# Two-layer Sobel and normalisation kernel: staged statistics moved four steps, order changed at the turn of images

## The chip, the cores and the metric

The kernel runs on one core of one Trainium2 chip. The metric is the device time of one execution in microseconds (us). The engines are TensorE (PE; PEld is its weight load), VectorE (DVE), ScalarE (ACT), GpSimd (POOL) and SyncE (SP), which here issues every DMA.

## The reference

```
def _gn(v):   # 32 groups over 64 channels: two channels share a mean and a variance
    ...
    return ((g - m) / jnp.sqrt(s + 1e-5)).reshape(v.shape)

x = x + sobel(_gn(x))        # sobel: sqrt(gx*gx + gy*gy + 1e-8), 3x3, zero padding, per channel
y = relu(_gn(x)) + 0.1
x = x + exp(einsum('bihw,ij->bjhw', log(y), E)) + bias
```

The input is 16 images of 64 channels of 256 by 256 float32 numbers. Both layers need the mean and variance of a whole image before they can work on any of it.

## The kernel before

The 128 partitions hold 64 channels of the upper half of an image and the same 64 of the lower half. An image lies in the on-chip tile `image` as 32 chunks (0 to 31) of 4 rows, 1024 numbers per partition each; two chunks make a pair, the unit of a load or store of 1 MB. One image is worked on at a time, while the next one is loaded piece by piece, because `image` is used again in place.

**Phase A** (first layer) has a step for each chunk, numbered as the chunk. POOL adds neighbouring rows (L243, `pair_rows`). In step k DVE forms a difference of chunk k-1 (`p_difference`, L360/L361/L364), the box sums of chunk k (`boxes`, L345), adds the root of chunk k-3 to the image (`add_root`, L375) and sums squares of chunk k-1 (`add_squares`, L370). PE makes the other difference from the box sums (`q_difference`, L613 to L623) and a part of the sum of squares (L633); ACT squares both (L514, L518), takes the root (L523), and squares the result with a running sum (L528). `add_squares` of a chunk waits for ACT's square (L518) of what PE made of that chunk.

**Phase B** (second layer) goes over the 32 chunks again: POOL clamps (L250), ACT takes the logarithm two chunks at a time (L566), PE multiplies by the mixing matrix (L650), ACT takes the exponential two chunks at a time (L570; the last two one by one, L562), and DVE adds the result to the image (`add_exp`, L441), called **add k** below. The four parts of PSUM are used in turn, so PE's product of chunk k waits for add k-4.

**Statistics of the next image.** DVE takes them in `bn_stats` passes of 512 columns, two to a chunk, in this order. Chunks 12 to 19 are loaded early into the buffer `late` and are read there in phase A, one pass per step (`stage_stats`, L383, steps 8 to 23). Then SP loads chunks 24 to 31 into the same buffer, and their statistics stand at the start of phase B (L296, `bn<-late`). Chunks 20 to 23 come into the box tile and are read after adds 1, 3, 5 and 7. Chunks 0 to 11 are loaded into `image` once the finished chunk has been stored, and their passes (`early_stats`) follow add k at k = 11, 12, 14, 15, 17 and so on to 27.

**SP's queue** is in order. In phase B it stores pairs, waits for each store to land, and loads the next image's pair in its place; at the end it copies chunks 24 to 31 from `late` into `image` as places come free, waits for those copies (`late_in`), and then issues the two 2 MB loads of the staged chunks 12 to 19 (the wait `stage_loaded` in L382 is for both). After the last staged pass it issues the loads of chunks 24 to 31 (`late_loaded`), then the halo rows, then the box tile's load.

**The turn of images.** `x_aggregate` (L304, L305) joins the passes, `x_square` (L310) finishes the pair of sums, PE averages over the groups (`group`, L643), and `x_group` (L316 to L326) makes mean and scale. They stand after adds 28, 29 and 30. After `group` PE runs passes whose result nobody reads (`warm`, L640; two of them here, five and three at the other change of phase). ACT's `pad` writes the image's mean into border columns and rows once the mean is there, and loads the table of the root. Step 0 of the next image then begins with `boxes` and `top` (L345, L332, L334), which wait for the pads by count.

The semaphore `padded` counts the five pads in order; `boxes` of chunks 0 and 1 waits for the fourth and fifth, `top` for the fourth.

Of the kernel before, what the change touches and what calls it, by code (L numbers as in the profile page):

```python
# [9 lines left out]
P = 128  # L10
ROWS = 4
BANK = 512
# [6 lines left out]
def build(nc, x, exp_param, bias, eye, neg_eye, group_mean, out):  # L19
    W = 256  # L20
    N = ROWS * W
    IMAGES, PAIRS, _, _ = x.shape
    C = P // 2
    CH = 2 * PAIRS
    HALF = CH * ROWS
# [2 lines left out]
    BROWS = BANK // W  # L28
    LATE = 8
    RING = 4  # L30
    EARLY = CH - LATE
    BOXED = EARLY - RING
    FRONT = BOXED - LATE
    LAG = LATE + RING
    LN_BUFS = 4
    FLT_MAX = 3.4028234e38

    WARM_A, WARM_Y, WARM_B = 2, 5, 3
    assert 2 * C == P and HALF % (2 * ROWS) == 0 and BANK % W == 0 and EARLY % 4 == 0 and LATE % GROUP == 0
    assert FRONT % 4 == 0 and LAG + 3 * FRONT // 2 + 2 <= CH and BN == 2  # L40

    with ExitStack() as ctx:
# [9 lines left out]
        image = sb("image", [P, (HALF + 2) * W])  # L52
# [6 lines left out]
        plus = sb("plus", [P, P])  # L59
# [9 lines left out]
        gx = sb("gx", [P, 2])  # L69
        sx = sb("sx", [P, 4])  # L70
# [9 lines left out]
        psum = [psum_pair[z // 2][:, z % 2 * N:(z % 2 + 1) * N] for z in range(4)]  # L80

        p_buf = work
        top_pair = work[1][:, 0:W + 2].rearrange("p (r w) -> p r w", r=1)
# [21 lines left out]
        padded = sem("padded")  # L105
# [21 lines left out]
        PADS = 5  # L127
# [163 lines left out]
        def _(dve):  # L291
# [7 lines left out]
            def x_aggregate(n):  # L299

                s = n * X_STATS
                dve.wait_ge(bn_done, n * CH + CH)

                v.memset(sx[:, 2:3], 0.0)  # L304
                v.bn_aggr(aggr[:], bn[:]).then_inc(x_stat, 1)  # L305

            def x_square(n):

                dve.wait_ge(x_stat, n * X_STATS + 1)
                v.tensor_scalar(aggr[:, 1:2], aggr[:, 0:1], aggr[:, 0:1], aggr[:, 1:2], ALU.mult, ALU.add).then_inc(x_stat, 1)  # L310
# [26 lines left out]
            def boxes(n, k, u, z):  # L337
                dve.wait_ge(pairs_done, n * CH + k + 1)
                if isinstance(k, int) and k < 2:
                    dve.wait_ge(padded, n * PADS + PADS - 1 + k)  # L340
                if not (isinstance(k, int) and k < RING):
                    dve.wait_ge(carry_used, n * CH + k - RING + 2)
                    dve.wait_ge(p_ready, n * CH + k - RING + 2)
                r = z * ROWS
                v.tensor_tensor(box[:, r:r + ROWS], pair_sum[:, u, :, 0:W + 1], pair_sum[:, u, :, 1:W + 2],  # L345
                                ALU.add).then_inc(box_done, 1)
# [31 lines left out]
            def phase_a(n, more):  # L378
                def stage_stats(i, odd):
                    if more:  # L380
                        if not odd:
                            dve.wait_ge(stage_loaded, n * LATE_LOADED + LATE_LOADED)  # L382
                        i = v.bn_stats(bn[:, bass.ds(FRONT * (BN * STAT) + i * STAT, STAT)], late[:, bass.ds(i * BANK, BANK)])  # L383
                        if odd:
                            i.then_inc(bn_done, 1)

                for k in range(4):
                    if k > 0:
                        p_difference(n, k - 1, k - 1)
                    boxes(n, k, k % 2, k)  # L390
                    if k == 0:
                        top(n)
                    if k == 3:
                        add_root(n, 0, 0)
                    if k > 0:
                        add_squares(n, k - 1, k - 1)

                def step(k, j):
                    p_difference(n, k - 1, (j + 3) % 4)
                    boxes(n, k, j % 2, j)  # L400
                    add_root(n, k - 3, (j + 1) % 4)
                    add_squares(n, k - 1, (j + 3) % 4)

                for j in range(4):
                    step(4 + j, j)
                with dve.Fori(0, LATE // 2) as t:
                    for j in range(4):
                        step(4 * t + 8 + j, j)
                        stage_stats(4 * t + j, j % 2)
                with dve.Fori(2 + LATE // 2, CH // 4) as t:  # L410
                    for j in range(4):
                        step(4 * t + j, j)
                p_difference(n, CH - 1, 3)
                add_root(n, CH - 3, 1)
                add_squares(n, CH - 1, 3)
                add_root(n, CH - 2, 2)
                add_root(n, CH - 1, 3)
# [25 lines left out]
            def phase_b(n, more):  # L443
                def late_stats(j):

                    if more:
                        if j == 0:
                            dve.wait_ge(late_loaded, n * LATE_LOADED + LATE_LOADED)
                        if j == LATE:
                            dve.wait_ge(boxed_loaded, n * 16 + 16)  # L450
                        if j < LATE:
                            chunk_stats(EARLY + j, late, j * N)
                        else:
                            chunk_stats(BOXED + j - LATE, box_flat, (j - LATE) * N)

                y_stats(n, late_stats)
                for j in range(1, LATE):
                    late_stats(j)

                def early_stats(k):  # L460
                    if more:
                        if k % 2 == 0:
                            dve.wait_ge(chunk_in[k // 2 % 2], n * PAIR_IN + (16 * (k // 4) + FIRST_IN[k // 2 % 2] + 16))
                        chunk_stats(k, image, k * N + W)

                for k in range(CH):
                    add_exp(n, k, k % 4)
                    if k % 2 == 1 and k < 2 * RING:
                        late_stats(LATE + k // 2)
                    for j in range(FRONT):  # L470
                        if LAG - 1 + 3 * j // 2 == k:
                            early_stats(j)
                    if more and k == CH - 4:
                        x_aggregate(n + 1)
                    if more and k == CH - 3:
                        x_square(n + 1)
                    if more and k == CH - 2:
                        x_group(n + 1)

            for first, signal, landed, step in first_loads():  # L480
# [14 lines left out]
        def _(act):  # L495
            a = nc.scalar

            def pad(n, first):

                act.wait_ge(x_stat, n * X_STATS + 4)  # L500
                a.copy(image[0:C, 0:W], gx[0:C, 0:1].broadcast_to([C, W])).then_inc(padded, 1)
                a.copy(image[C:P, (HALF + 1) * W:(HALF + 2) * W], gx[C:P, 0:1].broadcast_to([C, W])).then_inc(padded, 1)
                a.copy(top_pair[:, 0, 0:W + 2:W + 1], sx[:, 0:1].broadcast_to([P, 2])).then_inc(padded, 1)
                for u in range(2):
                    if not first:
                        act.wait_ge(mixed, n * CH - 1 + u)
                    a.copy(pair_flat[:, u, 0:ROWS * (W + 2)].rearrange("p (r w) -> p r w", w=W + 2)[:, :, 0:W + 2:W + 1],  # L507
                           sx[:, 0:1].broadcast_to([P, 2 * ROWS]).rearrange("p (r c) -> p r c", c=2)).then_inc(padded, 1)
                    if u == 0:
                        a.preload_act_table_set("sqrt_and_others")  # L510

            def square_p(n, k, u):
                act.wait_ge(p_ready, n * CH + k + 1)
# [88 lines left out]
        def _(pe):  # L602
# [34 lines left out]
            def warm(count, z):  # L637

                for _ in range(count):
                    nc.tensor.matmul(psum[z][:, 0:BANK], plus[:], image[:, W:W + BANK], start=True, stop=True)  # L640

            def group(src, signal):
                nc.tensor.matmul(psum[0][:, 0:2], grp[:], src[:], start=True, stop=True).then_inc(signal, 1)  # L643
# [11 lines left out]
            with pe.Fori(0, IMAGES) as n:  # L655
                pe.wait_ge(x_stat, n * X_STATS + 2)
                group(aggr, x_grouped)
                warm(WARM_A, 1)
                q_difference(n, 0, 0)
                for k in range(1, 4):  # L660
                    q_difference(n, k, k)
                    sum_squares(n, k - 1, k - 1)
                with pe.Fori(0, CH // 4 - 1) as t:
                    for j in range(4):
                        k = 4 * t + 4 + j
                        q_difference(n, k, j)
                        sum_squares(n, k - 1, (j + 3) % 4)
                sum_squares(n, CH - 1, 3)
                pe.wait_ge(y_squared, n * CH + CH - 3)
                warm(WARM_Y, 0)  # L670
                pe.wait_ge(y_stat, n * Y_STATS + 3)
                group(my, y_grouped)
                warm(WARM_B, 1)
                for k in range(4):
                    mix_channels(n, k, k)
                with pe.Fori(0, CH // 4 - 1) as t:
                    for j in range(4):
                        mix_channels(n, 4 * t + 4 + j, j)
# [30 lines left out]
```

## Time and profile before

| | us |
|---|---|
| median of 3 runs | 3764.01 |
| lowest and highest run | 3741.50 and 3768.36 |
| the profiled execution | 3785.92 |
| span from its first to its last instruction | 3784.1 |
| DVE busy in the span | 3471.6 |
| PE, ACT, POOL busy | 3474.8, 3233.2, 2212.9 |

The profile is of one execution of its own, 22 us above the median of the others. Its span leaves out 1.8 us before and after. "Busy" counts the time in which an engine carries out instructions; PE's includes the time in which a pipelined matmul drains.

### The profile page before, as it was taken

The page shows a single profiled execution, that of the slowest core. Times are in us where ns is not written, and L with a number is a line of the kernel's source. Part 1 is how long each engine was busy: PE and PEld are TensorE (multiplying, and loading weights), DVE is VectorE, ACT ScalarE, POOL GpSimd, SP SyncE. Part 2 cuts the span into 40 slices and gives each one's busy share as a digit, 9 for nine tenths or more (in the row PEclk, how much of TensorE's full clock was granted, in tenths as well). Part 3 has the DMA queues.
Part 4 walks back from the last instruction along what each step waited for, and adds up shares of the span by engine and source line. Part 5 has one row for each costly group of instructions (what it writes and reads, how often), then busy time and mean ns, then how long its engine had stood idle before and what let it go on. Part 6 is the DMA issues. An engine that isn't in the chain of part 4 may idle for free.

```text
span 3784.1 us, 37517 instructions
## 1 busy us (share of the span) xinstructions
PE 3474.8 (92%) x7808; PEld 1437.2 (38%) x7808; DVE 3471.6 (92%) x4560; ACT 3233.2 (85%) x3265; POOL 2212.9 (58%) x1032
## 2 busy tenths in 40 slices
PE   4998989999898998999989989899999999989998
PEld 1433334343343333433334333343333433334343
DVE  8998989999898998999989989899998999989995
ACT  3987978889798897988979889798897988979898
POOL 3746556475565655656556565565655656556574
PEclk9999999999999999999999999999999999999999
DMA  5174391734718247182561815618156191551904
GB/s 226 44 265 158 126 341 44 299 123 173 294 46 320 101 190 277 67 317 84 210 257 68 319 80 214 253 68 336 65 228 238 68 355 70 223 218 69 353 0 178
DMA packets 97330, 696.68 MB, mean 184 GB/s; under 512 B 10144, under 2 KB 12576, under 8 KB 12576
## 3 DMA queue, kind: packets, MB, share of 16 engines
q1 hardware_dynamic: 97312, 696.52, 47.9%
q14 instruction: 17, 0.14, 0.0%
q8 instruction: 1, 0.02, 0.0%
HBM read 365.13 MB, written 268.44 MB: 167 GB/s over the span
## 4 chain that ended last, share of the span: by engine, by line
DVE 31%; DMA 29%; issue 12%; ACT 8%; PE 8%; POOL 7%; DVEq 2%; SPq 2%; ACTq 0%; POOLq 0%
DMA out<-image 22%; DVE box L345 10%; DVE image L375 8%; POOL pair_sum L243 5%; PE psum L650 5%; DVE work_pair L364 4%; DMA late<-x 4%; DVE bn L383 2%; ACT work_pair L566 2%; DVE work_pair L361 2%; DVE psum L370 2%; DMA image<-late 2%; PE psum L613 1%; DMA image<-x 1%; ACT pair_sum L566 1%
## 5 line engine op out<-in xcount | busy, mean ns | idle before, releaser
L243 POOL TENSOR_TENSOR pair_sum<-image 128x1024 f32<-128x1024 f32 x512 | 1643.2, 3211 | 960.9 <-DVE work_pair L364 492.5
L613 PE MATMUL psum<-box,plus 128*128 128x512 f32 x2048 | 1124.2, 631 | 127.6 <-DVE box L345 111.2
L623 PE MATMUL psum<-box,minus 128*128 128x512 f32 x1792 | 928.2, 599 | 0.0
L514 ACT ACTIVATE work_pair<-work_pair 128x1024 f32<-128x1024 f32 x512 | 541.0, 1057 | 340.6 <-DVE work_pair L361 175.0
L441 DVE TENSOR_TENSOR image<-psum,image 128x1024 f32<-128x1024 f32 x512 | 610.1, 1214 | 85.2 <-ACT psum L570 84.9
L375 DVE SCALAR_TENSOR_TENSOR image<-psum,bias_sb,image 128x1024 f32 (+1 forms) x512 | 654.1, 1278 | 21.1 <-ACT psum L523 21.1
L613 PEld LDWEIGHTS psum<-box,plus 128*128 128x128 f32 x2048 | 358.1, 193 | 719.5 <-issue 665.4
L345 DVE TENSOR_TENSOR box<-pair_sum 128x1028 f32<-128x1028 f32 x512 | 625.5, 1222 | 1.7 <-ACT pair_sum L507 1.7
L523 ACT ACTIVATE psum<-psum,eps_sobel,sx 128x1024 f32<-128x1024 f32 x512 | 590.8, 1154 | 0.0
L528 ACT ACTIVATE psum<-image,sx 128x1024 f32 (+1 forms) x512 | 566.5, 1107 | 3.2 <-DVE image L375 3.2
L518 ACT ACTIVATE psum<-psum 128x1024 f32<-128x1024 f32 x512 | 515.1, 1006 | 46.6 <-PE psum L623 46.6
L364 DVE TENSOR_TENSOR work_pair<-box 128x1024 f32<-128x1024 f32 x384 | 530.8, 1382 | 0.0
L633 PE MATMUL psum<-work_pair,plus 128*128 128x512 f32 x1024 | 524.5, 594 | 5.3 <-ACT psum L518 5.3
L250 POOL TENSOR_SCALAR work_pair<-image,sy 128x1024 f32<-128x1024 f32 x256 | 284.7, 1114 | 401.1 <-DVE sy L432 232.0
L623 PEld LDWEIGHTS psum<-box,minus 128*128 128x128 f32 x1792 | 346.4, 193 | 443.0 <-issue 443.0
L650 PE MATMUL psum<-pair_sum,mix 128*128 128x512 f32 x1024 | 474.5, 606 | 32.3 <-ACT pair_sum L566 32.3
L650 PE MATMUL psum<-work_pair,mix 128*128 128x512 f32 x1024 | 474.3, 606 | 20.8 <-ACT work_pair L566 10.4
L570 ACT ACTIVATE psum<-psum 128x2048 f32<-128x2048 f32 x240 | 446.8, 1862 | 10.4 <-PE psum L650 2.5
L370 DVE TENSOR_TENSOR psum<-psum,work_pair 128x512 f32<-128x512 f32 x512 | 355.7, 695 | 87.8 <-ACT psum L518 87.8
L250 POOL TENSOR_SCALAR pair_sum<-image,sy 128x1024 f32<-128x1024 f32 x256 | 284.8, 1114 | 194.6 <-PE psum L650 194.6
L650 PEld LDWEIGHTS psum<-pair_sum,mix 128*128 128x128 f32 x1024 | 182.6, 189 | 324.1 <-issue 162.2
L650 PEld LDWEIGHTS psum<-work_pair,mix 128*128 128x128 f32 x1024 | 182.6, 189 | 312.4 <-issue 162.2
(65 smaller groups left out, 2442.7 us busy)
## 6 DMA issues: line engine op xcount, KB each, us to landing
out<-image SPq DMA_DIRECT2D x256, 1024.0 KB, 9.5
image<-x SPq DMA_DIRECT2D x180, 1024.0 KB, 8.6
late<-x SPq DMA_DIRECT2D x60, 2048.0 KB, 9.9
image<-late SPq DMA_DIRECT2D x60, 1024.0 KB
box<-x SPq DMA_DIRECT2D x15, 2048.0 KB, 7.6
image<-x SPq DMA_DIRECT2D x8, 2048.0 KB, 11.0
image<-x SPq DMA_DIRECT2D x32, 64.0 KB, 2.6
plus<-eye SPq DMA_DIRECT2D x1, 64.0 KB, 14.3
```

Of the source, the lines that this page charges most:

```text
L243: nc.gpsimd.tensor_tensor(pair_sum[:, u, :, 1:W + 1], rows3(k), rows3(k, ahead=1), ALU.add).then_inc(pairs_done, 1)
L250: nc.gpsimd.tensor_scalar(logs[k % LN_BUFS], image[:, k * N + W:(k + 1) * N + W], FLT_MAX, sy[:, 4:5], ALU.min, ALU.max).then_inc(clamped, 1)
L345: v.tensor_tensor(box[:, r:r + ROWS], pair_sum[:, u, :, 0:W + 1], pair_sum[:, u, :, 1:W + 2], ALU.add).then_inc(box_done, 1)
L364: v.tensor_tensor(dst, box[:, r - 1:r + ROWS - 1, 1:W + 1], box[:, r:r + ROWS, 0:W], ALU.subtract).then_inc(p_ready, 1)
L375: v.scalar_tensor_tensor(out=rows(k), in0=psum[z], scalar=bias_sb[:, 0:1], in1=rows(k), op0=ALU.add, op1=ALU.add, accum_out=y_sum[:, bass. ...
L441: v.tensor_tensor(rows(k), psum[z], rows(k), ALU.add).then_inc(final, 1)
L514: a.activation(p_buf[u], p_buf[u], ACT.Square)
L523: a.activation(psum[z], psum[z], ACT.Sqrt, bias=eps_sobel[:, 0:1], scale=sx[:, 3:4]).then_inc(rooted, 1)
L528: a.activation(psum[z], rows(k), ACT.Square, bias=sx[:, 1:2], accum_out=y_sq[:, bass.ds(k, 1)]).then_inc(y_squared, 1)
L613: nc.tensor.matmul(dst, plus[:], box[:, r:r + BROWS, 1:W + 1], start=True, stop=False)
L623: i = nc.tensor.matmul(dst, minus[:], box[:, r - 1:r - 1 + BROWS, 0:W], start=False, stop=True)
L650: i = nc.tensor.matmul(psum[u][:, b * BANK:(b + 1) * BANK], mix[:], logs[u][:, b * BANK:(b + 1) * BANK], start=True, stop=True)
```

## The change

The staged passes move from steps 8 to 23 to steps 12 to 27; the steps before them become a loop, and the four behind them are written out. At the turn the early passes follow adds 8, 9, 11, 12 and so on to 24, three adds sooner; `x_aggregate` follows add 26, `x_square` add 28, `x_group` add 29. ACT's pads come in another order, those that `boxes` waits for first, the table load last, with the counts that are waited for changed to match. Four passes of `warm` run at the turn in place of two, and all `warm` passes write the upper bank of their part of PSUM.

```diff
--- before.py
+++ after.py
@@ -28,6 +28,7 @@
     BROWS = BANK // W
     LATE = 8
     RING = 4
+    STAGE = 12
     EARLY = CH - LATE
     BOXED = EARLY - RING
     FRONT = BOXED - LATE
@@ -35,7 +36,7 @@
     LN_BUFS = 4
     FLT_MAX = 3.4028234e38
 
-    WARM_A, WARM_Y, WARM_B = 2, 5, 3
+    WARM_A, WARM_Y, WARM_B = 4, 5, 3
     assert 2 * C == P and HALF % (2 * ROWS) == 0 and BANK % W == 0 and EARLY % 4 == 0 and LATE % GROUP == 0
     assert FRONT % 4 == 0 and LAG + 3 * FRONT // 2 + 2 <= CH and BN == 2
 
@@ -337,7 +338,7 @@
             def boxes(n, k, u, z):
                 dve.wait_ge(pairs_done, n * CH + k + 1)
                 if isinstance(k, int) and k < 2:
-                    dve.wait_ge(padded, n * PADS + PADS - 1 + k)
+                    dve.wait_ge(padded, n * PADS + 1 + k)
                 if not (isinstance(k, int) and k < RING):
                     dve.wait_ge(carry_used, n * CH + k - RING + 2)
                     dve.wait_ge(p_ready, n * CH + k - RING + 2)
@@ -401,15 +402,15 @@
                     add_root(n, k - 3, (j + 1) % 4)
                     add_squares(n, k - 1, (j + 3) % 4)
 
-                for j in range(4):
-                    step(4 + j, j)
+                with dve.Fori(1, STAGE // 4) as t:
+                    for j in range(4):
+                        step(4 * t + j, j)
                 with dve.Fori(0, LATE // 2) as t:
                     for j in range(4):
-                        step(4 * t + 8 + j, j)
+                        step(4 * t + STAGE + j, j)
                         stage_stats(4 * t + j, j % 2)
-                with dve.Fori(2 + LATE // 2, CH // 4) as t:
-                    for j in range(4):
-                        step(4 * t + j, j)
+                for k in range(STAGE + 2 * LATE, CH):
+                    step(k, k % 4)
                 p_difference(n, CH - 1, 3)
                 add_root(n, CH - 3, 1)
                 add_squares(n, CH - 1, 3)
@@ -468,13 +469,13 @@
                     if k % 2 == 1 and k < 2 * RING:
                         late_stats(LATE + k // 2)
                     for j in range(FRONT):
-                        if LAG - 1 + 3 * j // 2 == k:
+                        if LAG - 4 + 3 * j // 2 == k:
                             early_stats(j)
+                    if more and k == CH - 6:
+                        x_aggregate(n + 1)
                     if more and k == CH - 4:
-                        x_aggregate(n + 1)
+                        x_square(n + 1)
                     if more and k == CH - 3:
-                        x_square(n + 1)
-                    if more and k == CH - 2:
                         x_group(n + 1)
 
             for first, signal, landed, step in first_loads():
@@ -498,16 +499,15 @@
             def pad(n, first):
 
                 act.wait_ge(x_stat, n * X_STATS + 4)
-                a.copy(image[0:C, 0:W], gx[0:C, 0:1].broadcast_to([C, W])).then_inc(padded, 1)
-                a.copy(image[C:P, (HALF + 1) * W:(HALF + 2) * W], gx[C:P, 0:1].broadcast_to([C, W])).then_inc(padded, 1)
-                a.copy(top_pair[:, 0, 0:W + 2:W + 1], sx[:, 0:1].broadcast_to([P, 2])).then_inc(padded, 1)
                 for u in range(2):
                     if not first:
                         act.wait_ge(mixed, n * CH - 1 + u)
                     a.copy(pair_flat[:, u, 0:ROWS * (W + 2)].rearrange("p (r w) -> p r w", w=W + 2)[:, :, 0:W + 2:W + 1],
                            sx[:, 0:1].broadcast_to([P, 2 * ROWS]).rearrange("p (r c) -> p r c", c=2)).then_inc(padded, 1)
-                    if u == 0:
-                        a.preload_act_table_set("sqrt_and_others")
+                a.copy(image[0:C, 0:W], gx[0:C, 0:1].broadcast_to([C, W])).then_inc(padded, 1)
+                a.copy(top_pair[:, 0, 0:W + 2:W + 1], sx[:, 0:1].broadcast_to([P, 2])).then_inc(padded, 1)
+                a.copy(image[C:P, (HALF + 1) * W:(HALF + 2) * W], gx[C:P, 0:1].broadcast_to([C, W])).then_inc(padded, 1)
+                a.preload_act_table_set("sqrt_and_others")
 
             def square_p(n, k, u):
                 act.wait_ge(p_ready, n * CH + k + 1)
@@ -637,7 +637,7 @@
             def warm(count, z):
 
                 for _ in range(count):
-                    nc.tensor.matmul(psum[z][:, 0:BANK], plus[:], image[:, W:W + BANK], start=True, stop=True)
+                    nc.tensor.matmul(psum[z][:, BANK:2 * BANK], plus[:], image[:, W:W + BANK], start=True, stop=True)
 
             def group(src, signal):
                 nc.tensor.matmul(psum[0][:, 0:2], grp[:], src[:], start=True, stop=True).then_inc(signal, 1)
@@ -655,7 +655,7 @@
             with pe.Fori(0, IMAGES) as n:
                 pe.wait_ge(x_stat, n * X_STATS + 2)
                 group(aggr, x_grouped)
-                warm(WARM_A, 1)
+                warm(WARM_A, 0)
                 q_difference(n, 0, 0)
                 for k in range(1, 4):
                     q_difference(n, k, k)
```

## Rows read from the trace of the kernel before

The images are counted from 1; the fifth one's phase A begins at 978.7 us.

**Rows 1.** The page's first part: busy us (share of the span) and instructions.
```profile
PE 3474.8 (92%) x7808; PEld 1437.2 (38%) x7808; DVE 3471.6 (92%) x4560; ACT 3233.2 (85%) x3265; POOL 2212.9 (58%) x1032
```

**Rows 2.** DVE's waits, whole span: us in total, times, longest us.
```profile
DVE psum L370 <- ACT psum L518: 87.8, 61, 3.5
DVE bn L383 <- DMA late<-x: 87.0, 13, 8.7
```

**Rows 3.** DVE's timeline, fifth image, phase A: start us, us, instruction, [idle before].
```profile
1004.56 1.57 DVE L364 TENSOR_TENSOR work_pair<-box 128x1024 f32<-128x1024 f32 x1
...
1008.99 1.58 DVE L364 TENSOR_TENSOR work_pair<-box 128x1024 f32<-128x1024 f32 x1
...
1025.03 0.69 DVE L383 BATCH_NORM_STATS2 bn<-late  x1 [7.06 <-DMA late<-x]
...
1034.80 0.70 DVE L370 TENSOR_TENSOR psum<-psum,work_pair 128x512 f32<-128x512 f32 x1 [0.88 <-ACT psum L518]
...
1096.92 1.22 DVE L364 TENSOR_TENSOR work_pair<-box 128x1024 f32<-128x1024 f32 x1
```

**Rows 4.** DVE's waits in phase A of the fourth image, which had no DMA wait.
```profile
DVE psum L370 <- ACT psum L518: 4.2, 3, 2.5
```

**Rows 5.** The same wait after the first and after the last turn.
```profile
DVE psum L370 <- ACT psum L518: 1.6, 1, 1.6
...
DVE psum L370 <- ACT psum L518: 3.5, 1, 3.5
```

**Rows 6.** The chain that ended last, fifth image: start us, us, piece.
```profile
1012.83 11.95 DMA late<-x
```

**Rows 7.** DMA issued at 1097.6 to 1098.5: count, size, us to landing.
```profile
late<-x SPq DMA_DIRECT2D x1, 2048.0 KB, 12.0
```

**Rows 8.** DVE's timeline, fifth image, end of phase A and inside phase B.
```profile
1140.24 1.27 DVE L296 BATCH_NORM_STATS2 bn<-late 128x6 f32<-128x512 f32 x2
...
1166.72 2.36 DVE L441 TENSOR_TENSOR image<-psum,image 128x1024 f32<-128x1024 f32 x2 [0.30 <-ACT psum L570]
1170.65 2.36 DVE L441 TENSOR_TENSOR image<-psum,image 128x1024 f32<-128x1024 f32 x2 [1.57 <-ACT psum L570]
1172.92 1.28 DVE L296 BATCH_NORM_STATS2 bn<-image 128x6 f32<-128x512 f32 x2
1174.50 1.22 DVE L441 TENSOR_TENSOR image<-psum,image 128x1024 f32<-128x1024 f32 x1 [0.31 <-ACT psum L570]
...
1178.43 1.23 DVE L441 TENSOR_TENSOR image<-psum,image 128x1024 f32<-128x1024 f32 x1 [0.38 <-ACT psum L570]
```

**Rows 9.** Second image: add 0, the second pair's load and its time to landing.
```profile
453.97 2.35 DVE L441 TENSOR_TENSOR image<-psum,image 128x1024 f32<-128x1024 f32 x2
...
465.09 0.35 SPq L156 DMA_DIRECT2D image<-x  x1
...
image<-x SPq DMA_DIRECT2D x1, 1024.0 KB, 9.8
```

**Rows 10.** DVE's timeline around the turn to the fifth image.
```profile
978.74 1.22 DVE L345 TENSOR_TENSOR box<-pair_sum 128x1028 f32<-128x1028 f32 x1
...
986.49 0.70 DVE L370 TENSOR_TENSOR psum<-psum,work_pair 128x512 f32<-128x512 f32 x1 [3.26 <-ACT psum L518]
```

**Rows 11.** The other engines' timeline at that turn.
```profile
970.79 4.65 POOL L243 TENSOR_TENSOR pair_sum<-image 128x1024 f32<-128x1024 f32 x2 [5.00 <-PE psum L650]
...
975.79 1.96 PE L640 MATMUL psum<-image,plus 128*128 128x512 f32 x4
...
978.07 1.28 ACT L510 ACT_TABLE_LOAD   x1
...
980.01 1.40 PE L613 MATMUL psum<-box,plus 128*128 128x512 f32 x2 [2.26 <-DVE box L345]
```

**Rows 12.** Stretches after the first and the fourth turn: busy us, granted clock, DMA.
```profile
281.00:285.00 4.00, 3.44 (x11) 1.82 (x10) 3.88 (x6) 1.33 (x3) 1.12 (x1) 1.00 1.00 360
...
981.00:984.00 3.00, 3.00 (x7) 1.93 (x6) 2.22 (x3) 1.06 (x1) 1.84 (x1) 0.50 1.00 410
```

## The prediction, made before the change was run

> **What bounds the kernel now.** I read the page's first part, then DVE's list of waits, then DVE's timeline image by image, because the list of busy times doesn't tell the two leading engines apart: PE and DVE both stand at 92% [rows 1], but PE's figure holds the draining of pipelined matmuls, while DVE's timeline has hardly a gap. So DVE sets the pace, and the question is which of its waits the change reaches. The list has two large ones: 87.0 us for `late<-x`, the staged chunks, 13 times, and 87.8 us for ACT's square, 61 times [rows 2]. The reader should see in the timeline that the first is one wait at the first staged pass of phase A (7.06 us in the fifth image), with a second, small one behind it (0.88), where ACT and PE start again from a standstill [rows 3].
>
> The 61 waits split up by counting. An image without a DMA wait has three of them in phase A, 4.2 us in all, 2.5 of that at the step after the turn [rows 4]. Three in each of 16 images are 48; the 13 left over belong to the 13 DMA waits. The wait after the turn is 1.6 us in its shortest case and 3.5 in its longest [rows 5]; over the 15 turns it sums to 39.0, a mean of 2.60, and with the first image, which has 1.6 too, to 40.6. The two others make (4.2 - 2.5) x 16, some 28. So 87.8 - 40.6 - 28 = 19 us are the echo of the DMA wait, and that wait costs 87 + 19 = **106 us** in this execution.
>
> **Part 1: the staged passes four steps later.** The pass and its 16 steps remain; only the place changes. A step without a pass takes 1008.99 - 1004.56 = 4.43 us [rows 3], so the first pass is wanted 4 x 4.43 = 17.7 us later. The longest wait was 8.7 us [rows 2], which leaves 9.0 us. The loads themselves took 11.95 us of the chain in the fifth image [rows 6], and their start doesn't follow DVE: they stand in SP's queue behind the phase B chain of stores, loads and copies. If the turn below brings DVE ahead by up to 3.9 us (1.9 in phase B and 2.0 of the wait behind it at the most), 5 us of margin remain. So all 106 us go; what comes late next is nothing on DMA.
>
> The price is at the other end. The buffer `late` is free four steps later, and behind it SP issues the two loads of chunks 24 to 31, then halos and box rows. In the fifth image the last staged pass ended at 1096.9, where L364 begins [rows 3]; the first pass that needs the new contents was at 1140.24 [rows 8]. Those 43.3 us become 43.3 - 17.7 = 25.6. The second load landed 12.0 us after its issue [rows 7], about 13 after the buffer was free, so 12 us of cover remain, and the queue entries behind it (halos, box rows) wait for work of later steps in any case. Cost nothing; without the cover it would be 15 us of total for each us that the load comes too late. Loop in place of written-out steps and the reverse: both kinds run at the same 4.4 us, no cost.
>
> **Part 2: early passes three adds sooner.** Phase B is paced by ACT in its first half and by DVE in its second. After add 9 DVE waits 1.57 us because that pair of adds has no pass between; there are 0.31 and 0.38 before adds 12 and 14, and hardly anything after that [rows 8]. The passes brought forward fill these 2.3 us and are then missing from the DVE-bound end. I count it out with an add at 1.13 (half of the 2.27 from 1170.65 to 1172.92), a two-pass chunk at 1.19 (1.28 less the 0.09 by which neighbours overlap: two adds of 2.36 take 2.27) and ACT's pair of exponentials every 3.93 us (1166.72 to 1170.65): from add 8, DVE waits some 0.3 us each at adds 14, 20 and 26 for ACT, and reaches `boxes` of the next image about 2.0 us sooner. PE's products then follow their adds by a tenth of a us in some places, so I take **1.9 us** per turn, 15 x 1.9 = 28.5; the ends are 0 and 2.3 (35).
>
> The passes now need their loads sooner. The tightest is the second pair: its chunk 2 is wanted after add 11, which by the same count ends 15.45 (add 0 to add 8, as in the fifth image) + 4 x 1.13 + 2 x 1.19 = 22.4 us after add 0 begins. In the image where that load was latest, it was issued 11.1 us after add 0 and took 9.8 [rows 9]: 20.9, so 1.4 us to spare. A wait of DVE there would hold the adds, and so the stores, and so the next loads. POOL, which counts passes before it begins the next image, was released by the mix, not by them [rows 11], and starts no sooner for it.
>
> **Part 3: the turn.** Aggregate, square and group mean move between adds: the same instructions, no DVE time won or lost. `x_group` now stands one add behind `x_square`, and PE must first finish its last product of the mix; by the count PE's mean is there 0.1 to 0.2 us before DVE asks. Adds 30 and 31 and `boxes` stand behind that wait. Taken as 0, with 0.5 x 15 = 7.5 as the upper bound.
>
> What the earlier mean changes is PE's idle time before the first product of the new image. Now the two passes run 1.96 us from 975.79, and PE then waits 2.26 us for the box sums [rows 11]. It finds the clock falling: the granted clock is 0.50 at 981 to 984 [rows 12], half of 2.4 GHz, and `add_squares` waits 3.26 us [rows 10]. After the first turn the clock was 1.00 throughout, and the same wait was 1.6 [rows 5, 12]. In the new order mix, mean and four passes follow without a break: four passes are 2 x 1.72 + 0.24 = 3.7 us, and end some 1.4 us before the box sums by my count. PE goes from 3.7 us of work into 1.4 of rest instead of from 2.0 into 2.26. I take the clock to hold: 15 x (2.60 - 1.57) = **15.4 us**; from below the bound is 0. If the clock were already half during the passes, they would take 6.9 us and hold the first product by some 2 us, 30 us over all; but it was 1.00 while the two ran, so this stays a bound. In the first image the passes start cold: about 1 us lost there and about 1 won by the pads.
>
> The pads' new order costs nothing: the pad that `boxes` needs comes first, and the table load of 1.28 us [rows 11], which stood ahead of the last pad, now ends before ACT's first square is wanted. The cover is the last two adds; without it 0.8 us of copies would show at most.
>
> Here the trace can be read with a rule that speaks against the turn. L364 takes 1.57 us in steps in which POOL's addition overlaps it and 1.22 where it doesn't [rows 3]. POOL's two row sums for the next image ended 3.3 us before `boxes` in the fifth image (970.79 + 4.65 against 978.74) [rows 10, 11]; in the new order I count about 1.2 us. If they slipped past, `boxes` would wait up to 1.2 us a turn, 18 in all. The Trainium skill, "SBUF — State Buffer", Who interferes with whom, says that a VectorE instruction with two SBUF inputs contends with a GpSimd instruction that reads SBUF, and that the second to issue blocks until the other ends; the trace agrees in kind, with 0.35 us on L364.
>
> **The sum**, against the profiled execution's 3785.9: 3785.9 - 106 - 28.5 - 15.4 = **3636**. The median of the runs shown is 22 us lower. No row shows where; if they had a shorter DMA wait, as their spread of 27 us suggests, the same floor is reached, and if not, the result is 3612 to 3614.
>
> **The rivals.** (a) The clock falls anyway: 3636 + 15.4 = 3651; for it speaks that some rest remains before the first product, against it that the rest is shorter than the 2.26 us after which it fell, and the work ahead of it longer. Chance 0.10. (b) The early passes meet loads that have not landed: the gain of part 2 goes, 3636 + 28.5 = 3664; 1.4 us of spare time is little, but it is the worst of 15 images. Chance 0.10. (c) POOL's row sums run into `boxes`: up to 3654, chance 0.03. (d) Part of the staged wait stays, because the chain of stores and loads runs later than in any image here: 3670 to 3735, chance 0.07; the whole of it coming back at step 12 (the move does nothing) would need loads 17.7 us later, 3742, chance 0.01. (e) Slower: the loads of chunks 24 to 31 come too late for the start of phase B. DVE would stand at L296 there, each us over 25.6 costs 15, and the gain of 150 us, 10 per image, is used up when the load takes 35.6 us from the freeing of the buffer, against 13. Chance 0.02. The forecast itself has 0.67.
>
> **How the numbers follow.** The range runs from 3612 (the other 22 us fully kept) to 3672, which takes in (a), (b), (c) and the bounds of part 3, and leaves out most of (d) and (e). About 1% is what a measurement of this kernel can tell from no change; 1% below 3764 is 3726. All cases but the end of (d) and (e) lie below that: faster 0.95, same 0.03, slower 0.02.
>
> **What will show it.** DVE's list of waits should have no `late<-x` row or one under 5 us; ACT's square should be waited for 48 times, some 53 us in all, with about 1.6 at each turn; granted clock 1.00 behind each turn; the wait of 1.57 us before add 10 gone, and add 0 to `boxes` of the next image 60.9 us instead of 62.8. I am wrong if a wait for `image<-x` or for `late<-x` at L296 stands in that list, or if the 61 waits for ACT stay, which would mean that they were no echo.

## The result, and the profile after

The changed kernel takes **3627.41 us** in the median (3627.35 to 3628.66), the kernel before 3766.16 in the runs beside it: a ratio of 0.965 (95% interval 0.961 to 0.969). The forecast was 3636, range 3612 to 3672.

First the page's first part, then DVE's waits over the whole span of the changed kernel (us in total, times, longest). Its line numbers are higher by one in most of DVE's part.

```profile
PE 3440.8 (95%) x7872; PEld 1419.1 (39%) x7872; DVE 3466.2 (96%) x4560; ACT 3231.1 (89%) x3265; POOL 2215.8 (61%) x1032
```
```profile
DVE psum L371 <- ACT psum L518: 54.9, 48, 3.3
DVE image L442 <- ACT psum L570: 48.7, 75, 8.1
DVE bn L297 <- DMA image<-x: 9.8, 4, 8.4
```

DVE does nearly the same work, 3466.2 us against 3471.6 in [rows 1], now 96% of the span. The row for `late<-x` in [rows 2] is gone, and ACT's square is waited for 48 times, not 61: the 13 waits that were counted off as an echo went with it. The longest of them, 3.3 us, is the first image's, where the four passes take 5.42 us and hold PE's first product. The waits for `image<-x` are those of the start, where 9.7 us stood before. ACT's exponentials (L570) are waited for 48.7 us in 75 places, where it was 84.9 us in 135.

Next the fourth turn, the place of [rows 10] and [rows 11], from the timeline of all engines.

```profile
942.72 4.68 POOL L244 TENSOR_TENSOR pair_sum<-image 128x1024 f32<-128x1024 f32 x2 [5.00 <-PE psum L650]
...
944.62 3.68 PE L640 MATMUL psum<-image,plus 128*128 128x512 f32 x8
...
948.29 1.22 DVE L346 TENSOR_TENSOR box<-pair_sum 128x1028 f32<-128x1028 f32 x1
...
949.56 1.13 PE L613 MATMUL psum<-box,plus 128*128 128x512 f32 x2 [1.26 <-DVE box L346]
...
954.35 0.70 DVE L371 TENSOR_TENSOR psum<-psum,work_pair 128x512 f32<-128x512 f32 x1 [1.57 <-ACT psum L518]
```

The four passes take 3.68 us, PE rests 1.26 where it rested 2.26 at this turn, and the wait of `add_squares` is 1.57 where it was 3.26. All 15 turns show 1.57, but the last, with 1.50. The windows view of the same turn has the clock, as [rows 12] had it (PE, PEld, DVE, ACT, POOL busy, then granted clock, DMA share, GB/s):

```profile
950.00:953.00 3.00, 3.00 (x10) 1.69 (x9) 2.74 (x4) 1.06 (x1) 1.28 (x1) 1.00 1.00 423
```

Last, phase B of the fifth image in DVE's timeline, the place of [rows 8]:

```profile
1111.05 2.35 DVE L442 TENSOR_TENSOR image<-psum,image 128x1024 f32<-128x1024 f32 x2
...
1131.16 2.34 DVE L442 TENSOR_TENSOR image<-psum,image 128x1024 f32<-128x1024 f32 x2
...
1136.93 2.52 DVE L442 TENSOR_TENSOR image<-psum,image 128x1024 f32<-128x1024 f32 x2
...
1162.81 1.88 DVE L306 BATCH_NORM_AGGREGATE aggr<-bn 128x2 f32<-128x384 f32 x1
...
1171.45 1.22 DVE L346 TENSOR_TENSOR box<-pair_sum 128x1028 f32<-128x1028 f32 x1
```

The gap of 1.57 us before add 10 is gone (adds 10 and 11 begin at 1131.16, right behind a pass). Of the three waits of some 0.3 us that the count had at adds 14, 20 and 26, only 0.08 to 0.11 us each remain: adds 13 and 14 take 2.52 us together where adds 10 and 11 take 2.34. The aggregate now fills DVE's time behind add 26. From add 0 to `boxes` it is 60.4 us; 62.8 before, 60.9 by the count.

The account closes for the two profiled executions. Going by their timelines, phase A without the wait after the turn is shorter by 108.6 us in all in the 13 stalled images, phase B and turn by 2.35 us 15 times (35.3), the wait after the turn by 1.04 us 15 times (15.5). The first image loses 0.8. Together 158.6, and 3785.9 - 3627.4 is 158.5. The profiled execution of the kernel before was a slow one: by the medians of 3741 to 3766 us the change is worth 114 to 139 us, and the rest was a longer staged wait (`stage_only` below).

### The profile page after: what moved, and what is told of

Same layout as the page of the kernel before. It is cut to its first block, busy times and chain, and to the rows that moved or that the text cites. A ratio compares the mean times of both kernels' runs of the same rounds, so it can differ in the third digit from the quotient of the medians.

```text
span 3625.6 us, 37645 instructions
## 1 busy us (share of the span) xinstructions
PE 3440.8 (95%) x7872; PEld 1419.1 (39%) x7872; DVE 3466.2 (96%) x4560; ACT 3231.1 (89%) x3265; POOL 2215.8 (61%) x1032
## 4 chain that ended last, share of the span: by engine, by line
DVE 44%; issue 17%; PE 13%; ACT 12%; POOL 8%; DVEq 3%; DMA 1%; ACTq 0%; POOLq 0%; SPq 0%
DVE box L346 14%; DVE image L376 12%; PE psum L650 11%; DVE work_pair L365 7%; ACT work_pair L566 6%; POOL pair_sum L244 4%; POOL work_pair L251 3%; DVE bn L384 3%; DVE psum L371 2%; DVE work_pair L362 2%; DVE image L442 2%; ACT psum L518 1%; DMA image<-x 1%; ACT work_pair L514 1%; DVEq L339 1%
## 5 line engine op out<-in xcount | busy, mean ns | idle before, releaser
L613 PE MATMUL psum<-box,plus 128*128 128x512 f32 x2048 | 1093.9, 616 | 50.5 <-DVE box L346 29.5
L623 PE MATMUL psum<-box,minus 128*128 128x512 f32 x1792 | 915.5, 592 | 0.0
L442 DVE TENSOR_TENSOR image<-psum,image 128x1024 f32<-128x1024 f32 x512 | 608.7, 1214 | 52.7 <-ACT psum L570 48.7
L613 PEld LDWEIGHTS psum<-box,plus 128*128 128x128 f32 x2048 | 346.3, 188 | 634.3 <-issue 578.6
L570 ACT ACTIVATE psum<-psum 128x2048 f32<-128x2048 f32 x240 | 446.8, 1862 | 10.6
```

Source lines behind the costliest of these rows:

```text
L442: v.tensor_tensor(rows(k), psum[z], rows(k), ALU.add).then_inc(final, 1)
L613: nc.tensor.matmul(dst, plus[:], box[:, r:r + BROWS, 1:W + 1], start=True, stop=False)
L623: i = nc.tensor.matmul(dst, minus[:], box[:, r - 1:r - 1 + BROWS, 0:W], start=False, stop=True)
```

## The experiments

All medians below are of 4 to 10 runs; the kernel before, run beside them, had medians of 3741 to 3750 us.

**stage_only.** The kernel before, with the staged passes moved and nothing else:

```diff
+    STAGE = 12
...
-                for j in range(4):
-                    step(4 + j, j)
+                with dve.Fori(1, STAGE // 4) as t:
+                    for j in range(4):
+                        step(4 * t + j, j)
...
-                        step(4 * t + 8 + j, j)
+                        step(4 * t + STAGE + j, j)
...
```


> The kernel before with the staged passes at steps 12 to 27 and nothing else of the change. Theory (the wait for the staged chunks and its echo are one cost of 106 to 108 us, and its start belongs to SP's queue, not to DVE): no late<-x row in DVE's waits, ACT's square waited for 48 times, some 69 us; the clock still falls behind the turns. Time 3785.9 - 108 = 3678, within 5 us in every run. Rival (the runs of the kernel before lie 22 us under its profile for another reason than the DMA wait): 3656.

Measured: 3676.93 us (3675.63 to 3676.98), against 3750.22 for the kernel before beside it; ratio 0.982 (0.975 to 0.989). DVE waits for ACT's square 48 times, 66.7 us; no wait for `late<-x`. So the wait and its echo are one cost: 108.5 us in phase A against the profiled execution of before, 73 us by the medians. It is also what scattered the runs: 3720 to 3777 us for the kernel before, 3729 to 3771 in `turn_only`, which keeps the wait, and 1.4 us from end to end here. The 22 us between the runs and the profile of before were that wait too: the rival's 3656 is out.

The trace of before shows what goes with the echo: behind each of its 13 staged waits the granted clock stood at 0.50 (in the fifth image over 1026 to 1031 us, after PE had worked for 0.84 of the 5 us from 1020 on), and in the fourth image, without a wait, it stayed at 1.00 there. No run separates this from the standstill that the prediction named.

**turn_only.** The changed kernel with the staged passes where they were:

```diff
-    STAGE = 12
+    STAGE = 8
```


> The changed kernel with the staged passes back at steps 8 to 23, so the turn and the early passes alone. Theory (the landing of the staged chunks is fixed from the start of phase B on, so DVE, coming sooner by 1.0 + 2.4 = 3.4 us, only waits longer): the waits for late<-x grow from 87 us by 13 x 3.4 = 44 to some 130 us, and the time is that of the kernel before or up to 20 us less, 3745 to 3766. Rival (the parts add up, each worth its own sum): 3766 - 51 = 3715.

Measured: 3741.41 us, against 3750.22 for the kernel before beside it; ratio 0.999 (0.995 to 1.002). Both gains of the turn are in its trace: 1.57 us of wait behind 14 turns and 1.50 behind the last, and 60.4 us from add 0 to `boxes`. DVE's wait in this kernel:

```profile
DVE bn L384 <- DMA late<-x: 117.8, 14, 12.0
```

It grew from 87.0 us [rows 2] by 31, where 44 were expected, and the longest from 8.7 to 12.0. From add 0 of an image to the landing of the loads for the next one's staged passes it is 107.1 us on the mean in the kernel before and 106.1 here: DVE comes some 3.4 us sooner, the loads hardly do. The same turn that is worth 50 us with the wait gone (3676.93 to 3627.41) is worth nothing that can be told from the scatter with it there: 9 us by the medians, 18 by the two profiled executions.

**stage_four_passes.** `stage_only` with four idle PE passes in the old order of the turn:

```diff
-    WARM_A, WARM_Y, WARM_B = 2, 5, 3
+    WARM_A, WARM_Y, WARM_B = 4, 5, 3
```


> The first kernel of this call with four idle PE passes at the turn in place of two, in the old order (aggregate, square and mean after adds 28, 29 and 30). Theory (what counts is PE's rest just ahead of the first product: the passes end at 975.8 + 3.7, half a us ahead of it): granted clock 1.00 at the turns, 1.57 us of wait there, 3678 - 15 = 3663. Rival (the earlier mean is what holds the clock, since PE still rests 3.2 us ahead of the group mean): 3678.

Measured: 3685.90 us, 9 us more than with two. Neither expectation holds. PE's timeline at the fourth turn, and the clock over the passes:

```profile
960.72 0.38 PE L644 MATMUL psum<-aggr,grp 128*128 128x2 f32 x2 [3.19 <-DVE aggr L311]
960.96 5.38 PE L641 MATMUL psum<-image,plus 128*128 128x512 f32 x8
966.17 1.02 PE L614 MATMUL psum<-box,plus 128*128 128x512 f32 x2
```
```profile
961.50:964.00 2.50, 2.50 (x4) 1.00 (x3) 2.36 (x10) 1.85 (x5) 0.00 (x0) 0.50 1.03 387
```

The clock falls to half as the passes begin, behind the rest of 3.19 us ahead of the group mean; they take 5.38 us where 3.68 were meant, and the first product follows them without a rest, because it is they that it waits for. At every second turn they take 6.4 to 6.7. This is the case that the prediction kept as a bound (passes at half clock that hold the first product). The wait after the turn goes up to 2.46 to 4.03 us.

The kernel before has the same fall, and the fifth image, from which the prediction was read, hides it. This is its turn to the fourth image, PE's timeline and the clock:

```profile
749.12 0.59 PE L643 MATMUL psum<-aggr,grp 128*128 128x2 f32 x2 [3.19 <-DVE aggr L310]
749.57 3.76 PE L640 MATMUL psum<-image,plus 128*128 128x512 f32 x4
```
```profile
749.50:752.50 3.00, 3.00 (x5) 1.22 (x5) 2.86 (x10) 1.95 (x5) 0.00 (x0) 0.50 0.99 418
```

The two passes take 3.76 us at half clock, where [rows 11] has 1.96, and PE then rests 0.26 us, not 2.26. It is so at 11 of the 15 turns (passes of 3.66 to 3.76 us), the first one among them, where [rows 12] begins only after the clock had come back. At three turns, to images 5, 6 and 11, the passes run at full clock and it falls behind the rest of 2.26 us; at the last turn it falls while they run.

**mean_late.** The changed kernel with the mean back in its old place, early passes and four passes kept:

```diff
-                    if more and k == CH - 6:
+                    if more and k == CH - 4:
                         x_aggregate(n + 1)
-                    if more and k == CH - 4:
+                    if more and k == CH - 3:
                         x_square(n + 1)
-                    if more and k == CH - 3:
+                    if more and k == CH - 2:
                         x_group(n + 1)
```


> The changed kernel with aggregate, square and group mean back after adds 28, 29 and 30; the early passes and the four idle PE passes stay. Theory (the early passes are worth their 35 us without the earlier mean; but PE then rests some 3 us ahead of the mean, the clock falls during the four passes and they hold the first product, as in stage_four_passes): 3686 - 35 = 3651, with waits of 2.5 to 4 us at the turns. Rival (the place of the mean is worth nothing when four passes run): 3627.

Measured: 3670.27 us, 19 us over the theory and 43 over the changed kernel. The turns behave as forecast (2.36 to 3.94 us of wait, behind a rest of 2.5 us ahead of the mean), but phase B does not keep its gain: add 0 to the end of add 31 is 62.15 us, where it was 62.84 before and is 60.48 in the changed kernel. DVE's timeline near the end of phase B:

```profile
1177.67 1.23 DVE L442 TENSOR_TENSOR image<-psum,image 128x1024 f32<-128x1024 f32 x1 [1.58 <-ACT psum L570]
1178.82 1.88 DVE L306 BATCH_NORM_AGGREGATE aggr<-bn 128x2 f32<-128x384 f32 x1
```

With the passes gone from adds 26 and 27, DVE runs ahead of ACT and waits 1.58 us before add 28, with the aggregate of 1.88 us standing behind that add. In the changed kernel the aggregate fills the gap. So the early passes alone give 0.7 us a turn: they fill the waits at adds 10, 12 and 14 and open this one. The earlier aggregate, square and mean give 1.7 on top of them, and can't be had without them, since the aggregate joins the passes. That it is the aggregate of the three that fills the gap is read from the timeline; it was not moved by itself.

**two_passes, three_passes, no_passes.** The changed kernel with other counts of idle passes (`WARM_A` = 2, 3, 0):

> The changed kernel with two idle passes at the turn in place of four. Theory (the passes hold the clock: with two, PE rests 1.4 + 1.7 = 3.1 us ahead of the first product): the clock falls behind most turns, the wait after the turn goes from 1.57 to some 2.6 us, 3627 + 15 = 3642. Rival (the order alone holds it, because the mix, the mean and the passes follow without a break): 3627.

> The changed kernel with three idle passes at the turn in place of four. PE then rests some 2.1 us ahead of the first product, against 1.26 with four and 2.98 with two. Theory (the length of the rest decides, and at some of the turns 2.1 us are too long, as 2.26 were in the kernel before): between the two, 3632 to 3642. Rival (the fourth pass is to spare): 3627, or 1 us less since the first image's cold passes are one fewer.

> The changed kernel with no idle passes at the turn. PE rests some 4.7 us ahead of the first product. Theory (the passes and not the order hold the clock): it falls at every turn, the wait there is 3 us or more, 3627 + 15 x 1.7 = 3652 or more. Rival (the passes' own work in PE's queue costs as much as it gives back): 3627 to 3640.

| passes | PE's rest ahead of the first product | turns of 15 behind which the clock fell | median us |
|---|---|---|---|
| 4 | 1.26 | 0 | 3627.41 |
| 3 | 2.12 | 11 | 3644.04 |
| 2 | 2.98 | 11 | 3645.63 |
| 0 | 4.80 | 15 | 3659.74 |

Two passes (3.6 us over the time expected) and none match their theories in kind; three passes cost 2 us more than the band expected. The order alone doesn't hold the clock, and the fourth pass isn't to spare: it is worth 17 us. A pass more is also a shorter rest here, so the table can't say which of the two holds the clock.

**stage16.** The changed kernel with `STAGE` = 16, the staged passes up to the last step:

> The changed kernel with the staged passes another four steps later, at steps 16 to 31. Theory (the price of moving them is at the other end: the buffer is freed 25.4 us ahead of its next use in the changed kernel, would be freed 7.65 us ahead here, and the loads land 12.8 us after it): a wait for late<-x of some 5.1 us at the start of phase B in each of 15 images, 77 us, time 3704, up to 3720 with an echo in the clock. Rival (SP's queue or the loads give way, or the wait is covered by the other work of the change of phase): 3627 to 3650.

Measured: 3732.72 us, 105 over the changed kernel. DVE's wait, then the fifth image's change of phase, and the clock in it:

```profile
DVE bn L297 <- DMA late<-x: 73.7, 15, 5.3
```
```profile
1136.43 0.58 PE L643 MATMUL psum<-my,grp 128*128 128x2 f32 x2 [6.15 <-DVE my L430]
1136.88 5.47 PE L640 MATMUL psum<-image,plus 128*128 128x512 f32 x6
...
1148.04 2.35 DVE L442 TENSOR_TENSOR image<-psum,image 128x1024 f32<-128x1024 f32 x2 [2.01 <-ACT psum L570]
```
```profile
1138.00:1140.00 2.00, 2.00 (x4) 0.88 (x3) 2.00 (x4) 1.90 (x5) 2.00 (x3) 0.50 0.93 389
```

The wait is as computed, 4.9 us an image, at the place named. It costs more than itself: the sums for the second layer stand behind it in DVE's queue, so PE, ACT and POOL start phase B late. And PE, which rests 6.15 us meanwhile, comes back at half clock: its three idle passes take 5.47 us, where they take 2.82 in the changed kernel, and hold the first product of the mix. DVE then waits for ACT before add 0 (2.01 us here, 0.48 to 2.14 over the 15 images, 20 us in all), which it doesn't in the changed kernel. 77 us were expected, up to 93 with an echo in the clock, and 105 came; some 11 of them are not traced to a place.

**early_six.** The changed kernel with the early passes another two adds sooner:

```diff
-                        if LAG - 4 + 3 * j // 2 == k:
+                        if LAG - 6 + 3 * j // 2 == k:
```


> The changed kernel with the early passes another two adds sooner, after adds 6, 7, 9, 10 and so on to 22. Theory (nothing is left to fill, since ACT's exponentials end phase B at the same time, and the first pair's load lands 14.4 us after add 0 begins while add 6 ends at 12.9): waits for image<-x of some 1.5 us per image appear, time 3627 to 3650. Rival (more of DVE's work ahead of the end still shortens phase B): under 3620.

Measured: 3670.53 us, 43 over the changed kernel. The fifth image:

```profile
1137.10 1.29 DVE L297 BATCH_NORM_STATS2 bn<-image 128x6 f32<-128x512 f32 x2 [1.17 <-DMA image<-x]
...
1176.24 1.23 DVE L442 TENSOR_TENSOR image<-psum,image 128x1024 f32<-128x1024 f32 x1 [1.69 <-ACT psum L570]
```

The wait for the first pair is there, 1.06 to 2.05 us, and behind it a second, of 1.69 us for ACT before add 26, where four adds now follow one another without a pass, as before add 28 in `mean_late`. The second doesn't grow with the first: in each of the 15 images phase B and turn take the first wait and 1.35 us more than in the changed kernel. So 22 of the 43 us are the waits for the loads, and 20 a constant, which put the time above the range expected. Whether the constant would stay if the loads were in time, no run shows.

**pads_old.** The changed kernel with the pads, the counts and the table load in the old order:

```diff
-                    dve.wait_ge(padded, n * PADS + 1 + k)
+                    dve.wait_ge(padded, n * PADS + PADS - 1 + k)
...
+                a.copy(image[0:C, 0:W], ...).then_inc(padded, 1)
+                a.copy(image[C:P, (HALF + 1) * W:(HALF + 2) * W], ...).then_inc(padded, 1)
+                a.copy(top_pair[:, 0, 0:W + 2:W + 1], ...).then_inc(padded, 1)
                 for u in range(2):
...
```


> The changed kernel with ACT's pads, the counts that are waited for and the table load in the order of the kernel before. Theory (they are hidden behind the last two adds in either order): 3627, at most 1 us more from the first image. Rival (the pads hold boxes or the first square at each turn): 3627 + 15 x 0.8 = 3639.

Measured: 3628.51 us (3627.69 to 3628.64): no difference but 1 us in the first image, whose phase A begins at 55.0 us and not at 54.0. At the turns the reordering is hidden.

## Why the prediction was right

**The staged wait** (106 us) was right in size and mechanism. It measured 108.6 against the profiled execution from which it was forecast, and `stage_only` shows it alone. In the runs with a lower time it was shorter, and they came down to the same floor, as the forecast's last lines on the sum supposed. The margin at the new place was forecast as 5 us; in the changed kernel's trace the loads land 6.9 us or more ahead of the first pass in every image. **The price at the other end** was right as well: 25.6 us of cover forecast, 25.4 found, of which the loads take 12.5 to 12.9; `stage16` uses it up, with the wait that rival (e) named at L296.

**Phase B** was mis-sized, 28.5 us for 35.3, and its text gave only half of the cause. "The passes brought forward fill these 2.3 us and are then missing from the DVE-bound end" is the step that fails: they fill them, but without them the end is not DVE-bound, and by `mean_late` 0.7 us are left. Redone with the numbers it gives, the count has a wait of some 1.7 us before add 28 unless the aggregate stands behind add 26. It named none, so it had the aggregate there, and came out near; but part 3 then called the aggregate's move "no DVE time won or lost", and with that move come 1.7 of the 2.35 us. The rest of the error is the three waits at adds 14, 20 and 26, counted as some 0.3 us each and found as 0.27 together.

**The clock** (15.4 us) was right in size, 15.5: 1.00 behind every turn, 1.57 us of wait. Its mechanism was right in part, and the size is partly luck. The text has the clock fall behind the rest of 2.26 us and takes it as 1.00 while the two passes ran; that is the fifth image, and holds at 3 of 15 turns. There the wait is 3.26 us, so this mechanism alone is worth 3 x 1.69, some 5 us. At 11 others the clock had fallen by the time the passes ran, behind the rest of 3.19 us ahead of the mean, which the prediction never prices; its sum covers them only because it takes the mean wait of all turns. The edit ends both rests. `no_passes` to `three_passes` show that the passes are needed, `stage_four_passes` and `mean_late` that the earlier mean is needed. Either alone fails; four passes behind a rest of 3.19 us make the kernel slower. The prediction had both in one sentence (mix, mean and passes without a break) but, having read one turn, no reason to think that the old order with four passes would lose.

**The first image** was forecast as even, 1 us lost and 1 won. It won 0.95 us at its start and lost 1.73 behind it.

**The mean's arrival** and the pads cost nothing, as said. POOL's row sums ended at 947.40, 0.9 us ahead of `boxes` at 948.29, where 1.2 were counted, so the rival of the shared port did not come into play here and remains untested.

**Rival (b)** did not happen, but its price may have been too low. Losing the gain was taken as its worst; in `early_six`, where every image waits for its first pair, phase B and turn take 62.8 to 63.8 us, more than the 62.75 of the kernel before.

**What the parts are worth together.** Against the median of 3750.22 beside both runs, the turn alone is worth 9 us, within the scatter (`turn_only`), the staged passes alone 73, and both together 123: the turn's 50 us count only where the DMA wait is at zero, as the sum had it.

## What to carry to other kernels

A wait whose end is set by a chain of transfers can absorb the gains upstream of it, as it did here; remove it first, and price the other edits against the kernel without it. Read a stretch that recurs in more than one of its copies before giving it a mechanism: one turn in 15 was read here, and it was of the rarer kind. Before a consumer is moved later, look at who needs its buffer next: here 25 us of cover were there, four steps more and it was gone. Where DVE and another engine are within some per cent of each other, work is best moved into the places where DVE waits for that engine, and each such place has to be found again after every move.

## What was not expected of the hardware

How often the granted clock falls is not graded by PE's rest at the turns: with 2.12 and 2.98 us it fell at 11 of 15 turns alike, with 1.26 at none and with 4.80 at all. Idle passes that begin behind a rest of 3.19 us may themselves run at half clock (four in 5.38 us for 3.68, two in 3.76 for 1.96), and four of them then hold the product that they were to serve. Nor does one kernel do the same at each of its turns: behind the same rest of 3.19 us the two passes of the kernel before ran at half clock at 11 turns and at full clock at three.
